# Reciprocals of products of two magnitudes in the last stage of a recurrent tower kernel

**Profiler page.** The page is one execution under the profiler, slowest core; times in us unless marked ns, Lnnn a source line. Parts: engine busy times, 40 slices in busy tenths (PEclk is TensorE's granted clock), DMA queues, the critical chain, the costliest instruction groups (busy, mean ns, idle before and its releaser), DMA issues. The chain is left out here.

```text
span 3741.8 us, 47824 instructions
## 1 busy us (share of the span) xinstructions
PE 3061.4 (82%) x13520; PEld 2571.3 (69%) x13520; DVE 1889.4 (50%) x5625; ACT 1267.9 (34%) x2514; POOL 1634.3 (44%) x1333
## 2 busy tenths in 40 slices
PE   8999999999999999776666576661799999447667
PEld 7888888878888888676666565661677777324545
DVE  1024330010143310399999999997121111499994
ACT  3235453232355542433233232322221211234343
POOL 4444444444444444356455555644400200265561
PEclk9999999999999999887888887885899999768788
DMA  4332334323323333401111101103211210220100
GB/s 143 97 107 94 108 119 163 123 90 97 108 95 103 117 126 118 127 23 40 29 28 38 30 23 40 40 18 97 85 68 51 80 72 23 99 79 26 51 28 6
DMA packets 181608, 281.31 MB, mean 75 GB/s; under 512 B 15330, under 2 KB 85346, under 8 KB 177250
## 3 DMA queue, kind: packets, MB, share of 16 engines
q1 hardware_dynamic: 165476, 244.09, 20.3%
q10 hardware_dynamic: 14976, 35.66, 2.6%
q0 software_dynamic: 1024, 0.07, 0.1%
HBM read 227.33 MB, written 52.43 MB: 75 GB/s over the span
## 5 line engine op out<-in xcount | busy, mean ns | idle before, releaser
L45 POOL TENSOR_TENSOR w_lo<-w_raw,w_hi 128x512 fp32r<-128x512 f32 x548 | 715.1, 1308 | 804.7 <-ACT w_hi L181 804.6
L38 PE MATMUL enc_mm<-x_hi,w_hi 128*128 128x512 f32 x1664 | 651.8, 392 | 22.5 <-DVE x_lo L45 21.2
L39 PE MATMUL enc_mm<-x_lo,w_hi 128*128 128x512 f32 x1664 | 649.6, 390 | 0.0
L40 PE MATMUL enc_mm<-x_hi,w_lo 128*128 128x512 f32 x1664 | 649.5, 390 | 0.0
L181 ACT CAST w_hi<-w_raw 128x512 fp32r<-128x512 f32 x548 | 339.5, 623 | 854.1 <-PE enc_mm L40 835.5
L612 DVE SCALAR_TENSOR_TENSOR prod<-qk 128x128 f32<-128x128 f32 x1024 | 514.2, 502 | 18.2 <-issue 16.8
L612 DVE SCALAR_TENSOR_TENSOR prod<-qx,qk 128x128 f32<-128x128 f32 x1024 | 451.3, 441 | 0.0
L717 PE MATMUL qkv_ps<-bias,ones_r 128*128 128x384 f32 x256 | 104.3, 407 | 336.1 <-ACT qk L512 304.8
L38 PE MATMUL qkv_ps<-wq_hi,s_hi 128*128 128x384 f32 x1024 | 375.2, 366 | 0.0
L38 PEld LDWEIGHTS enc_mm<-x_hi,w_hi 128*128 128x128 f32 x1664 | 313.8, 189 | 89.2 <-DVE x_lo L45 21.6
L573 POOL TENSOR_TENSOR wv<-wv 128x256 f32<-128x256 f32 x248 | 218.1, 880 | 355.6 <-DVE out_bd L651 342.6
(11 more groups left out here) (195 smaller groups left out, 5492.1 us busy)
## 6 DMA issues: line engine op xcount, KB each, us to landing
w_raw<-w_enc SPq DMA_DIRECT2D x548, 256.0 KB, 2.7
s_both<-s_out ACTq DMA_DIRECT2D x64, 256.0 KB, 2.2
s_raw<-s_both SPq DMA_DIRECT2D x64, 256.0 KB, 4.0
attended<-out_bd SPq DMA_DIRECT2D x32, 512.0 KB, 3.5
o_raw<-attended SPq DMA_DIRECT2D x16, 1024.0 KB, 6.8
mixed<-ri_out ACTq DMA_DIRECT2D x32, 512.0 KB, 2.7
states<-mixed SPq DMA_DIRECT2D x8, 2048.0 KB, 7.9
pre_i<-xT SPq DMA_DIRECT2D x8, 1024.0 KB, 10.8
```

The lines of the kernel that those rows point to most:

```text
L38: nc.tensor.matmul(out, w_hi, x_hi, start=start, stop=False, **more)
L39: nc.tensor.matmul(out, w_hi, x_lo, start=False, stop=False, **more)
L40: return nc.tensor.matmul(out, w_lo, x_hi, start=False, stop=stop, **more)
L45: return engine.tensor_tensor(lo, full, hi.bitcast(F32), ALU.subtract)
```

**Timings so far.**

| | before |
|---|---|
| time, median of 3 runs | 3721.91 us (3720.15 to 3724.43) |
| span of the profiled execution | 3741.8 us |
| VectorE busy, whole span | 1889.4 us (50%) |
| Pool busy, whole span | 1634.3 us (44%) |
| TensorE busy, whole span | 3061.4 us (82%) |
| last stage, 3480 to 3540 us: VectorE / Pool / TensorE / ScalarE busy | 54.38 / 33.89 / 43.45 / 25.39 us of 60 |

**Computes.**

```python
phase = jnp.arctan2(Ii * Rj - Ri * Ij, Ri * Rj + Ii * Ij)      # of states i and j
f = jnp.cos(phase) * strength[..., None]
sup_r = jnp.einsum('bijd,bjd->bd', f, R)
sup_i = jnp.einsum('bijd,bjd->bd', f, I)
norm = jnp.sqrt(jnp.sum(sup_r ** 2 + sup_i ** 2, axis=-1, keepdims=True) + 1e-08)
sup_r = sup_r / norm
sup_i = sup_i / norm
mr = sup_r @ meas_Mr.T - sup_i @ meas_Mi.T
mi = sup_r @ meas_Mi.T + sup_i @ meas_Mr.T
amp = jnp.sqrt(mr ** 2 + mi ** 2)
out = gelu(layernorm(amp @ post_W.T + post_b) * post_g + post_be)
...
h = relu(concatenate([out, r_x]) @ W_top1 + b_top1)
h = relu(h @ W_top2 + b_top2)
y = h @ W_top3
```

**Change tried.** The magnitudes of states 2h and 2h+1 are multiplied on Pool into `both[:, h]`, VectorE takes the reciprocal of that product, and Pool multiplies it back with each of the two magnitudes, which leaves the two reciprocals. `both` and the place of the reciprocals of the even states, `inv_a`, lie in the buffer of the squares, so ScalarE's squares of states 0 and 1 wait for the unit vectors of the tile before. The two reciprocals per tile stand at the end of VectorE's step.

```diff
--- before.py
+++ after.py
@@ -1058,6 +1058,7 @@
         r = sb("states", [P, 2, N, 2, D], F32)
         sq = sb("sq", [P, 2, 2, D], F32)
         inv = sb("inv", [P, N, D], F32)
+        both, inv_a = sq[:, 0], sq[:, 1]
         zero = sb("zero", [P, N, D], BF16)
         zeros = sb("zeros", [P, 2, D], BF16)
         unit = sb("unit", [P, N, 2, D], F32)
@@ -1088,8 +1089,9 @@
         w_in = [sem(f"top_w_in_{stage}") for stage in range(4)]
         w_hi_made, w_lo_made = sem("top_w_hi_made"), sem("top_w_lo_made")
         r_in, tx_in = [sem("r_in_0"), sem("r_in_1")], sem("tx_in")
-        sq_made, abs2_made, safe_made, abs_made, inv_made = (
-            sem("sq_made"), sem("abs2_made"), sem("safe_made"), sem("abs_made"), sem("inv_made"))
+        sq_made, abs2_made, safe_made, abs_made = (
+            sem("sq_made"), sem("abs2_made"), sem("safe_made"), sem("abs_made"))
+        both_made, both_inv, swapped, swap_read = sem("both_made"), sem("both_inv"), sem("swapped"), sem("swap_read")
         unit_made, cos_made, factor_made, wt_added = (
             sem("unit_made"), sem("cos_made"), sem("factor_made"), sem("wt_added"))
         diag_made, wt_made, wz_made, sup_made = sem("diag_made"), sem("wt_made"), sem("wz_made"), sem("sup_made")
@@ -1182,9 +1184,23 @@
                         pool.wait_ge(adding_steps, 2 * i - (1 if n < 2 else 0))
                     else:
                         pool.wait_ge(sup_made, i)
-                pool.wait_ge(inv_made, i * N + n + 1)
-                by = inv[:, n].unsqueeze(1).broadcast_to([P, 2, D])
+                pool.wait_ge(swapped, i * N + n + 1)
+                by = (inv if n % 2 else inv_a)[:, n if n % 2 else n // 2].unsqueeze(1).broadcast_to([P, 2, D])
                 nc.gpsimd.tensor_tensor(unit[:, n], r[:, slot, n], by, ALU.mult).then_inc(unit_made, 1)
+
+            def product_of_pair(i, h):
+
+                pool.wait_ge(abs_made, i * N + 2 * h + 2)
+                pool.wait_ge(abs2_made, (i + 1) * N)
+                nc.gpsimd.tensor_tensor(both[:, h], inv[:, 2 * h], inv[:, 2 * h + 1], ALU.mult).then_inc(both_made, 1)
+
+            def swap(i, h):
+
+                pool.wait_ge(both_inv, i * 2 + h + 1)
+                pool.wait_ge(abs2_made, (i + 1) * N)
+                nc.gpsimd.tensor_tensor(inv_a[:, h], both[:, h], inv[:, 2 * h + 1], ALU.mult).then_inc(swapped, 1)
+                pool.wait_ge(swapped, i * N + 2 * h + 1)
+                nc.gpsimd.tensor_tensor(inv[:, 2 * h + 1], both[:, h], inv[:, 2 * h], ALU.mult).then_inc(swapped, 1)
 
             def add_cosine(i, p):
 
@@ -1210,8 +1226,10 @@
 
             def step(s, slot, i, w, m, l):
                 if w:
-                    for n in range(N):
-                        unit_vector(s - 1, 1 - slot, n)
+                    for h in range(N // 2):
+                        swap(s - 1, h)
+                        for n in range(2 * h, 2 * h + 2):
+                            unit_vector(s - 1, 1 - slot, n)
                     for p in range(4):
                         add_cosine(s - 1, p)
                 if i:
@@ -1225,6 +1243,9 @@
                     squares_sum(s, 3)
                 if w:
                     weighted(s - 1, 1 - slot)
+                if i:
+                    product_of_pair(s, 0)
+                    product_of_pair(s, 1)
 
             in_steps(pool, step)
 
@@ -1241,7 +1262,9 @@
             def squares(i, slot, n):
                 if n == 0:
                     act.wait_ge(r_in[slot], 8 * (i - slot) + 16)
-                if some(i, i * N + n - 1):
+                if n < 2 and some(i, i):
+                    act.wait_ge(unit_made, (i - 1) * N + (4 if n == 0 else 3))
+                if n >= 2:
                     act.wait_ge(abs2_made, i * N + n - 1)
                 nc.scalar.activation(sq[:, n % 2], r[:, slot, n], ACT.Square).then_inc(sq_made, 1)
 
@@ -1379,9 +1402,9 @@
                 inverse.step(nc.vector.tensor_scalar(zero[:, n], inv[:, n], TINY, None, ALU.is_le))
                 nc.vector.tensor_tensor(inv[:, n], inv[:, n], zero[:, n], ALU.add).then_inc(safe_made, 1)
 
-            def reciprocal(i, n):
-                dve.wait_ge(abs_made, i * N + n + 1)
-                nc.vector.reciprocal(inv[:, n], inv[:, n]).then_inc(inv_made, 1)
+            def reciprocal(i, h):
+                dve.wait_ge(both_made, i * 2 + h + 1)
+                nc.vector.reciprocal(both[:, h], both[:, h]).then_inc(both_inv, 1)
 
             def cosine(i, p):
                 if p == 0:
@@ -1490,14 +1513,10 @@
                 if i:
                     for n in range(N):
                         safe(s, n)
-                    reciprocal(s, 0)
-                    reciprocal(s, 1)
                 if l:
                     row_low(s - 3, 2)
                 if w:
                     sum_states(s - 1)
-                if i:
-                    reciprocal(s, 2)
                 if l:
                     last_layer(s - 3)
                 if m:
@@ -1505,7 +1524,8 @@
                 if w:
                     sum_rest(s - 1)
                 if i:
-                    reciprocal(s, 3)
+                    reciprocal(s, 0)
+                    reciprocal(s, 1)
 
             in_steps(dve, step)
 
```

**Effect.** The edit cost 1.3% of the run time.

The kernel with the change took 3770.69 us (median of 4 runs, 3768.78 to 3773.02), the kernel before 3722.64 us: a ratio of 1.0129, 95% interval 1.0115 to 1.0144, 48 us slower. The forecast was slower, by 9 us, in a range of 3710 to 3748 us.

A forecast was written before the change was run, and what follows sets the result against it. The prediction took VectorE, nearly always busy in the last stage, to set the pace, with a ring through Pool. Per tile +22.7 + 1.5 - 23.0 gave about +1.2 us, near +10 us in eight: 3731 us, range 3710 to 3748.

The forecast's parts named there:

- serial chain: Last stage, weighting's end to cosine 2: Pool's operations run one after another, 22.2 us plus about 0.5, against 23.0 before.
- the saving: VectorE, last stage: two reciprocals fewer per tile, 6.7 us, or 53 us in eight tiles if only busy time counted.
- what the 6.7 us turn into: VectorE, last stage: the time of the two removed reciprocals per tile becomes waits of VectorE for Pool's serial chain.
- to the start of the first reciprocal: Chain on Pool after the weighting: one product, 1.5 us, then the reciprocal.
- reciprocal, until Pool goes on: Chain after Pool's first product: one reciprocal, 3.3 us.
- first two back-multiplications: Pool, after the first reciprocal: two products with the magnitudes, 2.9 us.
- first two unit vectors: Pool, after the first back-multiplications: two unit vectors, 5.2 us.
- first factor copy: Pool, end of the chain: one copy, 1.2 us, for which cosine 2 waits.
- contention, as a lump: Sum of states and cosines 0, 1 and 2 on VectorE now run beside Pool: 1 to 2 us per tile, 1.5 in the sum.
- The forecast's last link: VectorE, end of the chain: cosine 2 waits for Pool's first factor copy, then about 0.5 us for its first step.
- The rival in the prediction: Last stage: uncontended Pool durations, reciprocals start once the first product is there; 2 us won per tile, 3706 us; faster: 0.24.

**Why the prediction had the direction and not the size.**

The prediction said that VectorE's two saved reciprocals, 6.7 us per tile, turn into waits, because the stretch from the end of Pool's weighting to cosine 2 becomes a serial chain with six products in it. It gave about +1.2 us per tile and 3731 us in all. The kernel took 3770.69 us, 48 us more than before, and a tile took 61.7 us instead of 55.5, +6.2.

**The main cause.** The change gives Pool six products, 9.9 us per tile (79 us in the last stage), and it puts VectorE's reciprocals behind its sums. Both put more of the two engines' two-operand work side by side, where each operation takes longer. VectorE lost 6.7 us of reciprocals per tile, and its other operations, which nobody edited, took 13.2 us more. The dependent way from the end of Pool's weighting of the states to cosine 2 grew from 23.0 to 28.4 us in one tile (means of five tiles 22.1 and 28.1), and the weighting itself from 9.7 to 10.7 us. The cause has two parts, each shown by a run.

- *The length of the products.* With the six products cut to 8 of 512 columns, all else as in the change, the kernel took 3733.65 us, a ratio of 1.0034 to the kernel before where the change has 1.0129: 0.95 points, about 35 of the 48 us. They are not cheaper on the other engine: with all six on VectorE it took 3771.76 us, because Pool then waits 8.1 us for the first unit vector, and one of the six, 0.7 us alone, takes 2.8 us beside it.
- *The place of the reciprocals.* The kernel before made two of four reciprocals while Pool weighted the states (6.55 us within the 9.73 us of the weighting). The change puts its two behind the last sum of states, where Pool waits for them. Moving the four reciprocals of the kernel before to that place, with no other edit, took 3756.38 us, +0.91%; as four stand late there and two in the change, this shows that the place costs time and not how much of the 48 us it is. Putting one back right behind the guards in the kernel with the change, with its product ahead of Pool's weighting and the other product inside it, took 3749.23 us instead of 3770.69. The shares of the two parts don't simply add up: with small products as well it took 3727.14 us, so the second part is worth 21 us with Pool's full work and about 9 us (0.23 points, with intervals that just touch) without.

The traces give VectorE's time per tile, as means over five tiles of the last stage (us; "other" is its busy time less the long reciprocals):

| kernel | tile | reciprocals | other | idle |
|---|---|---|---|---|
| before | 55.5 | 13.3 | 38.8 | 3.3 |
| with the change | 61.7 | 6.6 | 52.0 | 3.0 |
| change, products of 8 columns | 58.0 | 6.6 | 45.9 | 5.5 |
| the same, one reciprocal early | 57.0 | 6.7 | 45.6 | 4.7 |
| before, four reciprocals late | 59.3 | 13.2 | 42.3 | 3.8 |

The change also makes ScalarE wait with the squares of states 0 and 1 until the unit vectors of the tile before are made, and no run took that alone. The traces speak against it as a cause: Pool waited 16.9 us for squares in the last stage with the change and 16.8 us before.

**What was right: the saving does not appear.** 6.7 us per tile less for VectorE gave nothing. Even with tiny products and one reciprocal back under the weighting the kernel was 0.11% slower than before (0.02 to 0.21%), not faster.

**The step that failed: what the 6.7 us turn into, and the terms of the chain.** The prediction said that the saved time turns into waits of VectorE, with 1 to 2 us of contention on top. VectorE's waits did not grow (3.3 us per tile before, 3.0 after); its operations did, by 13.2 us per tile. And the prediction took the length of the change's way from durations of single operations, which mis-sized several of its terms. By the timeline of one tile of the kernel with the change:

| from the end of the weighting to cosine 2, us | forecast | measured |
|---|---|---|
| to the start of the first reciprocal | 1.5 | 4.6 |
| reciprocal, until Pool goes on | 3.3 | 3.5 |
| first two back-multiplications | 2.9 | 2.6 |
| first two unit vectors | 5.2 | 4.6 |
| second two back-multiplications | 2.9 | 3.7 |
| second two unit vectors | 5.2 | 5.3 |
| first factor copy | 1.2 | 2.1 |
| to the pair product of cosine 2 | 0.5 | 2.0 |
| contention, as a lump | 1.5 | within the others |
| sum | 24.2 | 28.4 |

The largest miss is the first row. The forecast let the reciprocal start as soon as Pool's first product was there. But VectorE keeps its order, and ahead of the reciprocals stand the sum of states 0 and 1, the last layer, a rounding and two more sums. Before, they cost 0.4 to 1.3 us each; now the first of them starts beside Pool's weighting and takes 3.38 us, the two later sums take 1.67 and 2.18 us beside Pool's first two products, so that all that follows comes late, and the reciprocal starts at 3533.15, 4.6 us after the weighting's end. The weighting, which the forecast left at 9.73 us, takes 10.73 us, with that sum beside it (10.74 us also with the four reciprocals of the kernel before moved late, with no product anywhere), and that was not in the sum at all. These two are 4.1 of the 5 us that the forecast lacks per tile. The forecast's last link does not hold either: cosine 2 was to wait for the first factor copy, and in this tile VectorE was busy without a pause up to it; the way along VectorE is as long as the one along Pool.

**The contention was priced in the wrong place and too small.** The forecast knew that a pair product takes 2.2 us beside a Pool operation and 1.2 without. It put 1 to 2 us per tile on that for four operations and left out what the reciprocals had done: keep VectorE busy with work that lets Pool run. Measured in the last stage, pair products, cosine sums, the bf16 sums of zeros and the first sum of states together took 79.5 us longer, 9.9 us per tile, with 53 us of reciprocals gone. In the experiment that replaced each reciprocal (3.3 us) of the kernel before by three two-operand operations (3.1 us when alone), the kernel took 3798.45 us, +79 us: the first substitutes took 9.3 us beside Pool's weighting, and the weighting 11.7 us. Whoever takes a reciprocal out of VectorE's row here takes out time in which Pool works undisturbed.

The Trainium skill, "SBUF — State Buffer", section "Who interferes with whom", says that a VectorE instruction with two SBUF inputs contends with a GpSimd instruction that reads SBUF, and that one with at most one such input outside its two-port modes does not. The traces agree: sums of 128x1024 went from 1.21 to 3.38 us beside Pool, reciprocals stayed between 3.29 and 3.35 us.

**The rival in the prediction,** that Pool's operations run at their uncontended durations and the reciprocals start at once (3706 us), failed at its second half, as the first reciprocal started 4.6 us after the weighting and not at once, and held only in part at its first: back-multiplications ran in 1.27 us where VectorE was in a reciprocal, but over the last stage Pool's products took 1.35 to 1.89 us on average.

**What to carry to other kernels.**

Before an operation is taken off a busy engine, look at what the other engine does during it: here work that the neighbour could overlap was worth less than its duration (two of four reciprocals gone, nothing won), and work that it couldn't overlap cost more than its duration (3.1 us alone, 9.3 us beside Pool). When a change puts an operation in a chain between two engines, price its start from the whole row that stands ahead of it on its engine, at the durations those take beside the neighbour. And look where the removed operation stood: of four reciprocals here two ran under Pool's weighting, for whose results VectorE's next sums wait, and the change left none there.

**What the runs showed of the hardware.**

- In this stage every operation of Pool reads two operands from SBUF, and VectorE's operations with two such operands and Pool's take longer side by side. A 128x1024 product or sum of VectorE takes 1.21 us alone and 1.7 to 3.4 us beside Pool; a bf16 sum of 128x512 takes 0.41 us alone and 2.5 to 2.6 us at worst (3541.67, 2.50 us, in the trace of the kernel after). Pool's 128x512 product goes from 1.27 to 2.16 us, its weighting of four states from 9.7 to 11.7 us. That the engines take turns, operation by operation, would fit 3.38 us (about 1.21 and one of Pool's 2.35), but no run shows it.
- Two operands are not the only case: the comparison of the guard, with one 128x512 tile as operand and a bf16 result, takes 0.41 us alone and 1.37 us beside Pool.
- A reciprocal of 128x512 in VectorE takes 3.3 us, nearly five times a product (0.69 us), and neither engine feels the other during it: it stayed at 3.29 to 3.35 us, and with four reciprocals in a row Pool's unit vectors beside them took 2.34 us each.
- A Pool product of 128x512 takes 1.27 us undisturbed, 1.84 times VectorE's 0.69 us. The Trainium skill, "GPSIMD Engine Reference", section "3.1 Elementwise — side-by-side cycle accounting", has 1.96 times for a sum of 2048 columns; the ratio measured here, for 512 columns, is near it.
- What stays open: with small products and one reciprocal early, a tile still took 57.0 us against 55.5. Means of five tiles put +1.2 us of it into the weighting (10.9 for 9.7 us), inside which one small product stands that takes 1.19 us there, -0.4 us into the stretch to cosine 2 (21.7 for 22.1 us) and +0.7 us into the rest of the tile. What the added hand-overs between the engines cost by themselves was not measured. As to the rest, in one tile TensorE's granted clock was 0.50 in the 5 us in which it began to add the cosines (the lower of its levels, 1.2 GHz), against 0.62 in the like 4.5 us of the kernel before:

```profile
3534.00:3539.00 5.00, 4.67 (x9) 2.60 (x10) 4.47 (x7) 3.69 (x7) 0.00 (x0) 0.50 0.00 0
```

```profile
3555.00:3559.50 4.50, 4.04 (x9) 2.30 (x10) 4.43 (x6) 3.21 (x6) 0.04 (x1) 0.62 0.00 0
```

(The columns are the stretch, its length, busy us of TensorE, weight loads, VectorE, ScalarE and Pool, the granted clock, DMA share and GB/s.) TensorE had been busy 5.5 of the 10 us ahead of it there and 7.4 of 10 in the kernel before. How much of the 0.7 us comes from this was not measured.
